# First attention layer: turns written out, task slots moved, own plan for the first turn, selected keys stored in 8 KB rows

## The diff under test

Six things, all in the first attention and the stores of the front that feed it:

- The turns 1 to 14 are written out, in a Python loop instead of the hardware loop; counts that were put into registers are constants.
- `PLAN` puts several tasks into other slots, and the first turn has a plan of its own, `FIRST_PLAN`.
- For the second pair of groups, the 16 query DMAs are issued ahead of the 12 key DMAs, and the semaphore of both is split into one for queries and one for keys. In the first turn, half of the first pair's query DMAs are issued by ScalarE.
- `ks_dram` has the layout [4, 96, B, 4, 32], so that each row stored is 8 KB; its rotated parts are stored by the first turn instead of by the front, and the first turn's load of selected keys comes after all of its key and query DMAs.
- The memset of `kk` is moved from ahead of the first turn to slot 6 of it.
- Key tasks multiply by the copy `xT` instead of a slice of `xT_all`.

```diff
-                def keys(part):
-                    for j in range(4):
-                        sp.dma_start(io["ks_dram"][:, 32 * part:32 * part + 32, j].rearrange("b r g s -> r b g s"),
-                                     kst[32 * j:32 * j + 32, :, part]).then_inc(s_out, 16)
+def store_selected_keys(sp, io, kst, part, stored):
+    for j in range(4):
+        sp.dma_start(io["ks_dram"][j, 32 * part:32 * part + 32], kst[32 * j:32 * j + 32, part]).then_inc(stored, 16)
...
                 sp.wait_ge(s_nope, 4)
-                keys(0)
+                store_selected_keys(sp, io, kst, 0, s_out)
                 sp.wait_ge(s_v, 4)
                 sp.dma_start(io["vs_dram"].rearrange("(q a) s n -> (a s) q n", q=4), vst).then_inc(s_out, 16)
+                sp.wait_ge(late_loaded, 16 * 2)
                 sp.wait_ge(s_sum, 4)
-                keys(1)
-                keys(2)
-                sp.wait_ge(late_loaded, 16 * 2)
...
 PLAN = {
-    1: ["s2_01"], 2: ["krot_0"], 3: ["s2t_0"], 4: ["tok"], 5: ["kn_01"], 7: ["s2_23", "krot_1"], 8: ["v_00", "trq"],
-    9: ["p2_01", "s2t_1"], 10: ["y", "v_10"], 11: ["v_01"], 12: ["v_11"], 13: ["qrot_0"], 14: ["qn_0"], 15: ["qrot_1"],
-    16: ["qn_1", "kn_23"], 17: ["p2_23"], 18: ["krot_2"], 19: ["qrot_2"], 20: ["qn_2"], 21: ["krot_3", "qn_3"],
+    1: ["s2_01"], 2: ["krot_0"], 3: ["tok"], 4: ["s2t_0"], 6: ["krot_1"], 7: ["s2_23"], 8: ["kn_01", "v_00"],
+    9: ["trq"], 10: ["s2t_1", "p2_01"], 11: ["v_10"], 12: ["y", "v_01"], 13: ["v_11"], 14: ["qrot_0"], 15: ["qn_0", "qrot_1"],
+    16: ["qn_1"], 17: ["kn_23", "krot_2"], 18: ["p2_23", "qrot_2"], 19: ["qn_2"], 20: ["krot_3"], 21: ["qn_3"],
     22: ["qrot_3", "trk"],
 }
-GATE_SLOT = 12
+SHUFFLE_SLOT = 10
+FIRST_PLAN = {
+    0: ["krot_0"], 1: ["krot_1"], 2: ["tok"], 3: ["kn_01"], 6: ["trq"], 7: ["qrot_0"], 8: ["qn_0", "qrot_1"], 9: ["qn_1"],
+    10: ["krot_2"], 11: ["qrot_2"], 12: ["kn_23", "krot_3"], 13: ["qn_2"], 14: ["qrot_3"], 15: ["qn_3"], 16: ["trk"],
+}
+GATE_SLOT = 13
...
-    P2_EXP, P2_PROBS = (4, 10), (6, 12)
-    LATENTS, KEY_ROTATION, ADD_Y = 5, 6, 16
+    P2_EXP, P2_PROBS = (5, 11), (7, 13)
+    LATENTS, KEY_ROTATION, ADD_Y = 4, 5, 16
...
             body(Turn("first", 0))
             body(Turn("second", 0))
-            with engine.Fori(1, B - 1) as b:
+            for b in range(1, B - 1):
                 body(Turn("body", b))
             body(Turn("last", B - 1))
             body(Turn("drain", B))
...
+                    if t.mode == "first":
+                        for part in (1, 2):
+                            store_selected_keys(sp, io, selected_keys_of(g), part, selected_stored)
...
+                        if pair == 0:
+                            shuffle_keys()
+                            shuffle_queries(range(4) if t.attends else (0, 1))
+                        else:
+                            shuffle_queries(range(4))
+                            shuffle_keys()
+                    if t.mode == "first":
+                        sp.wait_ge(selected_stored, SELECTED_DMAS)
+                        load_selected()
...
-                nc.gpsimd.memset(kk[D0:128, 1:17, :], 0.0).then_inc(const, 1)
-                pool.wait_ge(const, 4)
 
                 def body(t):
                     for s in range(SLOTS):
+                        if t.mode == "first" and s == 6:
+                            pool.wait_ge(rs_ready, 1)
+                            nc.gpsimd.memset(kk[D0:128, 1:17, :], 0.0).then_inc(kk_zero, 1)
+                            pool.wait_ge(kk_zero, 1)
...
                     for s in range(SLOTS):
+                        if t.mode == "first" and s == SHUFFLE_SLOT:
+                            act.wait_ge(q_rot, 2)
+                            act.wait_ge(q_plain, 2)
+                            for j in (2, 3):
+                                for part in range(4):
+                                    act.dma_start(qT[32 * part:32 * part + 32, j, 0:2, :],
+                                                  qst[32 * j:32 * j + 32, part, 0:2, :]).then_inc(q_loaded[0], 16)
...
                     if n[:4] == "krot":
                         for half in range(2):
-                            last = mm(bank[:, T * half:T * half + T], w_k[:, 1 + half, int(n[-1]), :], g["xT_all"][:, ds(T * t.pb, T)])
+                            last = mm(bank[:, T * half:T * half + T], w_k[:, 1 + half, int(n[-1]), :], xT[:])
...
-    io["ks_dram"] = nc.dram_tensor("ks_dram", [B, D0, 4, 4, KEEP], F32).ap()
+    io["ks_dram"] = nc.dram_tensor("ks_dram", [4, D0, B, 4, KEEP], F32).ap()
```

More of the change, by code:

```diff
@@ L114, with selected_keys_of @@
 LOWEST = -3.0e38
+def selected_keys_of(g):
+    return g["pT"][:].rearrange("p (x b g s) -> p x b g s", b=B, x=3, g=4)
+def store_selected_keys(sp, io, kst, part, stored):
+    for j in range(4):
+        sp.dma_start(io["ks_dram"][j, 32 * part:32 * part + 32], kst[32 * j:32 * j + 32, part]).then_inc(stored, 16)
 def phase_front(nc, sem, io, g):
@@ L157, in phase_front @@
         tsn = ph.sb("tsn", [128, 2, 2, B, KEEP])
-        kst = g["pT"][:].rearrange("p (b x g s) -> p b x g s", b=B, x=3, g=4)
+        kst = selected_keys_of(g)
         vst = g["val"][:].rearrange("p (k n) -> p k n", k=4)
@@ L233, in _ @@
                     for half in range(2):
-                        last = nc.gpsimd.tensor_tensor(kst[:, :, 1 + half, k, :], tc[:, k % 2, half], tsn[:, k % 2, 1 - half], ALU.add)
+                        last = nc.gpsimd.tensor_tensor(kst[:, 1 + half, :, k, :], tc[:, k % 2, half], tsn[:, k % 2, 1 - half], ALU.add)
                     last.then_inc(s_sum, 1)
@@ L344, in nope @@
                     act.wait_ge(s_ps, k + 1)
-                    nc.scalar.copy(kst[:, :, 0, k, :], keys_bank(k, 0).rearrange("p (b s) -> p b s", b=B)).then_inc(s_nope, 1)
+                    nc.scalar.copy(kst[:, 0, :, k, :], keys_bank(k, 0).rearrange("p (b s) -> p b s", b=B)).then_inc(s_nope, 1)
                 def value(k):
@@ L467 @@
 class Turn:
-    UNITS, PLAN = UNITS, PLAN
+    UNITS, PLAN, FIRST_PLAN = UNITS, PLAN, FIRST_PLAN
     OF_BATCH = {"s2_01", "s2_23", "s2t_0", "s2t_1", "p2_01", "p2_23", *V_ORDER}
@@ L483, in uses @@
         all_ = [n for s in sorted(cls.PLAN) for n in cls.PLAN[s]]
-        of_batch = [n for n in all_ if n in cls.OF_BATCH]
+        first = [n for s in sorted(cls.FIRST_PLAN) for n in cls.FIRST_PLAN[s]]
         return {
-            "first": [n for n in all_ if n not in cls.OF_BATCH | cls.OF_BEFORE],
+            "first": first,
             "second": [n for n in all_ if n not in cls.OF_BEFORE],
@@ L512, in tasks @@
     def tasks(self, s):
-        return [n for n in self.PLAN.get(s, []) if n in self.order]
+        plan = self.FIRST_PLAN if self.mode == "first" else self.PLAN
+        return [n for n in plan.get(s, []) if n in self.order]
     def bank(self, n):
@@ L643, in phase_attend0 @@
             "sq_ready", "sse_ready", "rs_ready", "rv_ready", "latents_ready", "kr_mul", "kr_ready"))
-        gate_ready = S("gate_ready")
+        gate_ready, kk_zero = S("gate_ready"), S("kk_zero")
         nqT_ready, k1_ready, val_ready = S("nqT_ready"), S("k1_ready"), S("val_ready")
         rot_mul, q_rot, k_rot, q_plain, k_plain = S("rot_mul"), S("q_rot"), S("k_rot"), S("q_plain"), S("k_plain")
-        qk_loaded = [S("qk_loaded0"), S("qk_loaded1")]
+        q_loaded = [S("q_loaded0"), S("q_loaded1")]
+        k_loaded = [S("k_loaded0"), S("k_loaded1")]
         s2T_ready, m2_ready, s2_ready, e2_ready, z2_ready, r2_ready, p2_ready, p2T_ready = (S(n) for n in (
@@ L651, in phase_attend0 @@
             "ystats_ready", "ymv_ready", "yvar_ready", "yrstd_ready", "yn_ready", "resid_ready"))
-        OWN_DMAS = 28
+        Q_DMAS, K_DMAS = 16, 12
         def turns(engine, body):
@@ L711, in body, with load_selected @@
                                          ).then_inc(vsd_loaded, 16)
[L712 to L718, removed]
+                    def load_selected():
+                        sp.dma_start(ksb[:], io["ks_dram"][:, :, ds(t.pb, 1)].rearrange("j r o g s -> r j (o g) s")).then_inc(sel_loaded, 16)
+                    if t.projects and t.attends:
+                        sp.wait_ge(misc_full, t.full("s2_23"))
+                        load_selected()
                     for pair in range(2):
@@ L722, in body @@
                         groups = slice(2 * pair, 2 * pair + 2)
[L723 to L746, removed]
+                        def shuffle_keys():
+                            sp.wait_ge(k_rot, 4 * t.pb + 2 * pair + 2)
+                            sp.wait_ge(k_plain, 2 * t.pb + pair + 1)
+                            if t.attends:
+                                sp.wait_ge(scores_full, t.unit(12 * pair + 11))
+                            for j in range(4):
+                                for part in range(3):
+                                    sp.dma_start(kT[32 * part:32 * part + 32, j, groups, :],
```

(56 more changed lines are left out.)

## What the kernel has to compute

```python
nq = _rms(x @ w_cq, g_qnorm)
q = concat([nq @ w_dq_nope, _rope(nq @ w_dq_rope)])            # 16 heads x 96
k1, v1 = latent keys (plain part per head, one shared rotated part), latent values
_, idx = top_k((x @ w_imp)[..., 0], 32); sel = x[sorted idx]
ks, vs = sel @ w_selk (last 64 of each head rotated), sel @ w_selv
kw, vw = x @ w_wink (last 64 of each head rotated), x @ w_winv
a1 = _attn(q, k1, v1, causal=True)
a2 = _attn(q, ks, vs, causal=False)
a3 = _attn(q, kw, vw, causal=True)
out = (g0 * a1 + g1 * a2 + g2 * a3) @ w_proj                   # gates of the batch
```

## Where the time went without the edit

| what | before |
|---|---|
| median of three runs | 1947.04 us |
| the profiled execution: its own time, its span | 1946.48 us, 1944.3 us |
| instructions | 39838 |
| busy in the span: PE, DVE, ACT, POOL | 86%, 64%, 55%, 41% |
| granted TensorE clock, mean of the span | 0.921 of full speed |
| DMA queue of the kernel's transfers | 79986 packets, 100.09 MB, 19.2% of 16 engines |
| instruction queues | 97 packets, 0.79 MB and 26 packets, 0.43 MB |

### Its profile

One profiled execution on the slowest core, in us unless ns is written; L12 is line 12 of the kernel. 1 busy time (PEld: TensorE's weight loads), 2 busy tenths in 40 slices (PEclk: granted clock), 3 DMA queues, 4 the chain that ended last, 5 costly groups with the idle time before them and its releaser, 6 DMA issues. The chain is left out here.

```text
span 1944.3 us, 39838 instructions
## 1 busy us (share of the span) xinstructions
PE 1675.0 (86%) x10344; PEld 1103.5 (57%) x10360; DVE 1244.7 (64%) x4939; ACT 1065.3 (55%) x3690; POOL 791.4 (41%) x832
## 2 busy tenths in 40 slices
PE   6479989999989998998999998584499998599997
PEld 4246656666666665665666565343255555456655
DVE  5357667766776676776677676524457777356665
ACT  2137766766676676676666677212187775122221
POOL 2335455545555555555555554202235444000011
PEclk8779999999999999999999999576599999599999
DMA  4332222222122222222212221642000000000000
GB/s 151 91 82 53 55 59 69 51 58 63 43 60 65 55 54 56 69 50 59 63 45 57 65 55 24 214 142 83 6 12 12 5 11 1 1 7 6 12 12 11
DMA packets 80109, 101.31 MB, mean 52 GB/s; under 512 B 27169, under 2 KB 35946, under 8 KB 79986
## 3 DMA queue, kind: packets, MB, share of 16 engines
q1 hardware_dynamic: 79986, 100.09, 19.2%
HBM read 32.24 MB, written 6.82 MB: 20 GB/s over the span
## 5 line engine op out<-in xcount | busy, mean ns | idle before, releaser
L1012 ACT ACTIVATE at_p<-at_p,at_nm 128x256 f32<-128x256 f32 (+1 forms) x1024 | 456.3, 449 | 311.3 <-DVE at_nm L902 308.9
L768 POOL TENSOR_TENSOR at_p<-at_p,at_rz 128x512 f32<-128x512 f32 x384 | 399.6, 1042 | 473.0 <-DVE at_rz L909 471.3
L902 DVE CUSTOM_DVE_ANT_0 at_p<-at_psS,at_e_mask 128x256 f32<-128x256 f32 (+1 forms) x1024 | 313.2, 353 | 179.1 <-PE at_psS L1051 174.1
L1051 PE MATMUL at_psS<-at_kk,at_qT 128*128 128x512 f32 (+1 forms) x1024 | 411.1, 504 | 10.1 <-issue 5.5
L1140 PE MATMUL at_psT<-main_ident,at_p 128*128 128x128 f32 x1536 | 236.1, 277 | 35.4 <-ACT l_pT L678 33.2
L1140 PEld LDWEIGHTS at_psT<-main_ident,at_p 128*128 128x128 f32 x1536 | 190.1, 143 | 112.5 <-issue 49.0
L1012 ACT ACTIVATION_READ_ACCUMULATOR at_p<-at_p,at_nm 128x1 f32 x1024 | 194.8, 190 | 0.0
L1051 PEld LDWEIGHTS at_psS<-at_kk,at_qT 128*128 128x128 f32 x1024 | 167.7, 194 | 34.7 <-issue 19.0
L1738 POOL TENSOR_TENSOR at_p<-at_p,at_rz 128x512 f32<-128x512 f32 x96 | 99.4, 1041 | 135.7 <-DVE at_rz L1832 135.6
L2251 PE MATMUL moe_ps<-main_xT_all,moe_e_w 128*128 x320 | 149.4, 601 | 2.0 <-PEq L2306 2.0
L2162 ACT ACTIVATE moe_s<-moe_ps,moe_e_b 128x512 f32<-128x512 f32 x80 | 55.0, 687 | 156.7 <-PE moe_ps L2251 156.7
(11 more groups left out here) (297 smaller groups left out, 2982.0 us busy)
## 6 DMA issues: line engine op xcount, KB each, us to landing
at_qT<-at_qst SPq DMA_DIRECT2D x512, 64.0 KB, 2.0
at_kk<-at_kst SPq DMA_DIRECT2D x384, 64.0 KB, 2.0
ffn_w<-w SPq DMA_DIRECT2D x16, 1024.0 KB, 9.3
ks_dram<-l_pT SPq DMA_DIRECT2D x12, 256.0 KB, 4.7
at_ksb<-ks_dram SPq DMA_DIRECT2D x16, 192.0 KB, 2.4
main_resid<-x SPq DMA_DIRECT2D x8, 256.0 KB, 5.5
at_xT<-main_xT_all SPq DMA_DIRECT2D x8, 256.0 KB, 2.3
out<-moe_out SPq DMA_DIRECT2D x8, 256.0 KB, 2.0
```

Of the source, the lines that this page charges most:

```text
L768: nc.gpsimd.tensor_tensor(pv, pv, rz[:, r, 0:n_].unsqueeze(2).to_broadcast([128, n_, 512 // n_]), ALU.mult).then_inc(norm_ready, 1)
L902: nc.vector.tensor_tensor_reduce(p[:, s % P_RING, w * i:w * i + w], psS[:, s % 3, w * i:w * i + w], mask[:, 256 - w:256], -1.0, FLT_MAX, A ...
L1012: last = nc.scalar.activation(seg, seg, ACT.Exp, bias=nm[:, r, i:i + 1], scale=-1.0, accum_out=z[:, r, i:i + 1])
L1051: return nc.tensor.matmul(out, lhsT, rhs, start=start, stop=stop, skip_group_check=True)
```

## Measured

The edit saved 3.2% of the run time.

The changed kernel takes 1889.09 us (median of 4 runs, 1883.8 to 1889.87) against 1945.99 us of the kernel before (median of 4, 1944.94 to 1961.27): a ratio of 0.968, 95% interval 0.964 to 0.973, faster by some 57 us. The forecast was 1875 us, range 1850 to 1900 us.

A forecast was written before the change was run, and what follows sets the result against it. The prediction took TensorE to bound the kernel inside a turn; 48 + 11 + 10 = 69 us gave 1878 us, and a little more from VectorE no longer setting counts in registers gave 1875 us, range 1850 to 1900 us.

The forecast's parts named there:

- the gap at each turn's end: VectorE idles 4.64 us before the next turn's first instruction, the loop jump's price; TensorE waits 32.3 us over 13 jumps.
- the moved slots: In the turn, waits for the shared key's rotation and selected scores' copy, 22.7 us together, shrink by half, 11 us.
- the start: Before the first matmul, eight stores (11.64 us) and the memset (some 4 us) leave the way; 10 us kept of 15.
- written-out turns return the 48 us: At the turns' ends, writing out returns both 32.3 us of waiting at jumps and 16 us of lower clock.
- The lower clock after the gap: Just after the jump, two score matmuls take 1.92 us against 1.02; about 1.2 us a turn with neighbours, 16 in all.
- the load of the selected keys would now arrive late: Second turn's first selected-score task waits for the load behind the second pair's 28 moves; 10 us kept of 15.

## Afterwards

### Why the forecast of 1875 us held in size and missed in its terms

The forecast said: TensorE bounds the turn; the gap at each turn's end, the price of the loop's jump, costs 48 us and goes when the turns are written out; the moved slots give 11 us; the start keeps 10 us; 69 us in all. The kernel became 57 us faster, inside the range, but its terms were not the measured ones: the jump alone gave nothing that the kernel's time shows, the slots at most a third of their term, the start nothing, and two stretches had no term. Measured, the turns written out and the order of the moves give 56.1 us together, everything else in the turns 3.4 us, the start 0.1 us, the last turn and its end 10.9 us and the rest 0.6 us, and the expert layer takes 13.7 us back. That the sum came near is in part luck: the order of the moves, which had no term, made the largest term come true.

**The main cause** is a pair of parts that is worth what neither is alone. In the kernel before, TensorE met two delays in the same stretch of each turn, between its two products of queries and selected keys (in slots 1 and 7): VectorE's idle gap at the loop's jump, and the arrival of the second pair of groups' queries, whose 16 moves stood behind 12 key moves in one queue. In the turn that was looked at the queries landed some 2.3 us before the second product started, so without the jump they become the wait.

| kernel | us a turn | ratio to before |
|---|---|---|
| before | 69.34 | 1 |
| before, turns written out | 68.58 | 0.9985 (0.9956 to 1.0014) |
| before, queries ahead of keys | 68.89 | 0.9946 (0.9912 to 0.9981) |
| before, both | 65.33 | 0.9667 (0.9608 to 0.9726) |
| the whole change | 65.09 | 0.9682 (0.9637 to 0.9726) |
| the whole change, loop put back | 68.48 | 0.9927 (0.9894 to 0.9961) |
| the whole change, keys ahead of queries | 67.24 | 0.9878 (0.9838 to 0.9918) |

Over 14 turns the two parts alone give 10.5 and 6.2 us and together 56.1 us.

**That written-out turns return the 48 us** was the step that failed. The gap itself was read rightly: VectorE idled 4.64 us ahead of a copy that had nothing to wait for, it idles so in all three kernels with the loop (57.9 us over 13 jumps where the loop was put back), and in none that is written out. The counts in registers, which went together with the loop, are not the price: where the loop was put back, its first turn had them but no jump ahead of it and took 65.92 us, the others 68.3 to 70.2 us. The Trainium skill, page "Runtime: NRT & Kernel Launch", section "Instruction fetch mechanics", says that a taken branch to code outside the window already fetched stops the engine until it is fetched, and that this is one reason to write kernels out in full where possible. The traces agree with the stop; no run here shows that the fetch is what takes the 4.5 us. Writing out alone gave no gain here: TensorE then waited 51.7 us for the queries over 15 turns in place of 32.3 us over 13 jumps at the turn's end. The sum took the wait that ended last off the path and put nothing in its place. The rows that would have shown it were in the trace of the kernel before. Two of its turns have no jump ahead of them, the first of the loop and the last, and there TensorE waited 3.44 and 5.79 us for the same queries. The first of the loop took 68.75 us against 69.38 us in the mean of the 13 behind a jump: 0.6 us a turn, near the 0.75 us that writing out alone gave, in place of the 3.7 us a turn of the forecast. The order of the moves, which the forecast gave no term of its own, was the other half of the main cause.

**The lower clock after the gap**, 16 us in the forecast, was near in size, but it was not the jump's alone. Over 200 to 1080 us the granted clock is 0.99 before and 1.00 after, and 0.97 where only the turns were written out. In the 14 turns before, it was at the lower of its two levels (1.2 and 2.4 GHz) in eight short stretches, 27 us together, which is worth some 14 us (an estimate: half of that time). Seven of them came behind the gap at a jump, so six of the 13 jumps had none, and one behind the wait of 3.44 us for the queries. With the turns written out alone TensorE idled some 3.4 us for the queries in each turn, and the lower level took 51 us. With both parts together, and after the whole change, none of the 14 turns had it.

**The moved slots** were to give 11 us. The whole change has 65.09 us a turn, the kernel with only the two parts 65.33 us: everything else in the turn is worth 3.4 us over 14 turns. The waits for the rotation of the shared key and for the copy of the selected scores fell from 22.7 to 3.6 us, but the new slots brought a wait of 22.3 us for the copy of the plain keys, 1.6 us a turn: two tasks that take turns in the same one of the two PSUM banks came to stand too near each other, so the second waits until ScalarE has copied the first one out.

**The start** was to keep 10 us of 15 and kept 0.1. The way was cleared as forecast: the first matmul of the first attention started 14.8 us earlier. That the load of the selected keys would now arrive late was named; its size was taken too small. TensorE waited 19.43 us for it, more than the 17.3 us by which the first score matmul had come forward. With the load issued ahead of the second pair's 28 moves the wait was gone, the transposition of the shared key in the second turn (`trk`) came 20.0 us earlier and the kernel took 1872.43 us.

**Two stretches had no term.** The last turn and its end are 10.9 us shorter; with the queries moved ahead alone they are already 10.7 us shorter, so this comes from the order of the moves, through the 5.79 us wait and, by its place, the matmuls at the lower clock after it. And the expert layer, whose code the change leaves as it was, took 13.7 us longer in the profile. The granted clock stood near 0.5 for longer. The busy time in stretches of it, before and then after (start:end and length; PE, PEld, DVE, ACT and POOL busy, number of instructions; clock, DMA share, GB/s):

```profile
1273.00:1290.00 17.00, 14.98 (x72) 7.48 (x75) 1.69 (x5) 3.60 (x6) 0.00 (x0) 0.56 0.18 63
1290.00:1310.00 20.00, 16.94 (x178) 7.56 (x166) 3.73 (x8) 2.39 (x4) 0.00 (x0) 0.91 0.78 277
1310.00:1330.22 20.22, 11.91 (x169) 6.83 (x169) 3.44 (x8) 1.20 (x2) 0.00 (x0) 0.88 0.12 30
```

```profile
1202.50:1219.50 17.00, 14.05 (x52) 6.52 (x56) 1.67 (x5) 3.22 (x5) 0.00 (x0) 0.52 0.19 63
1219.50:1239.50 20.00, 18.30 (x130) 7.52 (x122) 2.26 (x5) 1.19 (x2) 0.00 (x0) 0.50 0.63 218
1239.50:1259.50 20.00, 17.51 (x143) 7.24 (x142) 2.66 (x5) 1.79 (x3) 0.00 (x0) 0.63 0.18 62
```

It is not tied to one part of the change: the same stretch took 89.5 us in the profile of before, 91.5 with the two parts alone and 90.3 with the early load, but 102.9 with the turns written out alone, 102.9 with the loop put back, 101.5 with the keys ahead and 108.8 us with the queries ahead and the loop kept. Both lengths come with and without the loop, with the old slots and the new. Executions of one kernel lie up to 23 us apart too (1931 to 1954 us for the turns written out alone). Each kernel has one profile, so how often either comes in one kernel is not known. What decides it was not tried and stays open.

### What to carry to other kernels

A wait that ends last hides the one that ends just before it. Ahead of a sum, ask at the same place what comes second, and look for a turn of the same trace in which the first wait is missing (here the first turn of the loop and the turn behind its exit): it shows what is left when that wait is gone. In a queue that issues one transfer every 0.63 us, put the transfers in the order in which they are needed; a single load behind 28 moves cost all that an earlier start had won, 19.43 us of waiting against 17.3 us.

### What the runs showed of the hardware

- A jump back of the hardware loop left VectorE idle for about 4.5 us (57.9 us over 13 jumps). The kernel before with its turns written out had no such gap, though its instruction queues moved 0.66 MB more (1.18 + 0.70 MB against 0.43 + 0.79 MB); with the queries ahead as well, its turns repeated to 0.01 us.
- Moves of 64 KB from SBUF to SBUF were issued by SyncE at about 0.63 us each (12 in 7.50 us, 16 in 10.46 us), and eight stores of 256 KB took 8.45 us to issue in rows of 8 KB and 11.64 us in runs of 512 bytes.
- In an unchanged layer TensorE's granted clock stood at the lower level, but for brief returns, until 54 to 56 us after the layer's first matmul in three kernels and until about 81 us after it in the other five (in one of these it fell once more). In the turns written out alone it stayed there for a stretch of 47.8 us in which TensorE was busy for 42.92 us. The stretch from the first matmul to the gather of the output took 89.5 to 91.5 us in the three and 101.5 to 108.8 us in the five.
